# Sliding-window normalisation on eight cores: corrections moved behind the scans, accumulating stores moved behind the edge copies, two more chunks with one wide logarithm, and all numerator bands in fp32

## Chip, cores and metric

The kernel runs on all 8 cores of one Trainium2 chip. The batch of 16 images is split, two images to a core, and no core needs another's data. The metric is the device time of the slowest core in microseconds (us).

## What is computed

```python
x = x + conv(_gn(x), w_h, b_h, w_c, b_c, w_r1, b_r1, w_r2, b_r2, w_p, b_p)   # layer 0
x = x + ratio(_gn(x))                                                       # layer 1
# ratio, with WINDOW = (1, 5, 20):
s = box_sum(box_sum(x, 1, w0), 2, w1)              # 5 wide along the image row
num = box_sum(s * s, 3, w2)                        # 20 wide along the channels
d = box_sum(box_sum(box_sum(x * x, 1, w0), 2, w1), 3, w2)
denum = d * norm[None, :, :, None]                 # norm counts the pixels under the window
out = jnp.nan_to_num(num / denum, nan=FILL)
```

`x` is (16, 56, 56, 384) in fp32. `_gn` normalises over 32 groups of channels. Layer 0 mixes channels with three matrices and a small gate computed from channel means; layer 1 is the ratio above, added to its input.

## The kernel before

Channels lie on the 128 partitions in three tiles (KT = 3), pixels along the free dimension. An image has seven chunks of eight rows (448 pixels each), so a core has fourteen chunks; the code numbers them `done` = 0 to 13, and this text calls them D0 to D13. D0 to D6 are the first image, D7 to D13 the second.

Each engine has its own block and walks the same written list of items (ROUND_READ, ROUND_FOLD, ROUND_FIRST, ROUND_BOTH, ROUND_LAST, near line 518); an item makes an engine issue what that engine has for it, and an engine with nothing for it passes on. So the order of the words in these lists is the order of each in-order queue; there is no planner. A word is `what:chunk.tile`, with `@1` or `@2` for another image than the round's own.

- ROUND_FIRST projects the first image (layer 0): `project` is 16 matmuls into one of two PSUM banks (`L1434`), `keep` evicts them on ACT into `x1` (`L887`) and squares them for the statistics (`L892`).
- ROUND_BOTH projects the second image while the first one's ratio is computed. An iteration takes the ratio of chunk c and prepares chunk c+2.
- ROUND_LAST does the rest of the first image's ratio (D4 to D6) and all of the second's.

For the ratio of a chunk: `window` (DVE scans, `L1207`) makes the 5-wide sums; `fix` (DVE, `L1217`) corrects the cut windows at the row ends; `square` (ACT, `L902`) squares the normalised values; `energy` (DVE scans, `L1230`, and the scaling of cut windows, `L1238`) sums those; `ssq` (ACT, `L914`) squares the window sums. `edges` (`copy_edges`, `L643`) copies the few channels that a 20-wide box needs from the neighbour tile: four small DMAs, all on SP's queue for the first image, two on SP's and two on POOL's for the second. `edge` (DVE, `L1259`) splits these into high and low halves. `low` (DVE, `L1249`) writes what bf16 loses of the squared sums, for the numerator.

On TensorE `own_channels` multiplies by the band of ones inside a tile and `near_channels` (`L1332`) by the edge rows. The denominator uses one fp32 matmul with `band32` (`L1327`). The numerator of D0 to D5 uses two bf16 matmuls instead, with the high half (`L1322`) and the low half (`L1323`); that of D6 to D13 one fp32 matmul.

D0 to D6 go tile by tile: `tile` on PE makes one denominator (two banks, so it waits for the logarithm two tiles back) and one numerator, ACT makes Ln and Exp of the denominator (`L928`, `L931`), and `quotient` on DVE multiplies (`L1266`). D7 to D13 go by chunk: `dens` and `nums` on PE make three of each, `logs` makes one Ln and one Exp over all three banks (`L948`, `L951`), `ratio` multiplies (`L1278`). D13 alone splits these by tile again and adds `x1` (`L1282`), and SP stores it.

The other thirteen results are added in memory, by POOL: an accumulating DMA of 703.5 KB per chunk (`L753`, `L762`). Before the change it is issued at `quotient:c.2` or `ratio`, that is, where POOL comes to that word:

```python
elif what == "quotient" and n == KT - 1:
    pool.wait_ge(s_rat, KT * (done + 1))
    pool.wait_ge(s_st[c], 16 * i)
    pool.dma_start(out_v[i - 1, c], ratio(done), accum_op=ALU.add)...
elif what == "edges" and i == B:
    copy_edges(pool, i, c, EDGES[1::2], s_ep)
```

Waits to know: `keep` of the second image overwrites `x1`, so it waits for the first image's `window` scan of that tile and for `square`; `ssq` waits for `fix`; `edges` waits for `ssq` and for the scaling at the end of `energy`; `edge` waits for the copies; `tile:c` waits for `edge:c`; `window:c@2` waits for `keep:c`. `moments1`, `gather` and `norm1` make the second image's statistics, and nothing of D7 can be normalised before them. SP also issues ten shifted copies for a later chunk (`L591`) and the store of `x1` (`L707`) in each iteration, POOL six smaller shifted copies.

Of the kernel before, what the change touches and what calls it, by code (L numbers as in the profile page):

```python
# [1522 lines left out]
```

## Time and profile before

| what | value |
|---|---|
| time, median of 3 runs | 309.05 us (307.19, 309.05, 310.29) |
| the profiled execution, slowest core | 307.44 us |
| its span from first to last instruction (core 3) | 305.6 us |
| spans of the eight cores | 301.0 to 305.6 us |
| granted TensorE clock, mean by core | 0.954 to 0.975 |

A profile is one execution on the slowest core. Starts are microseconds from the start of the span. PE is TensorE's matmuls, DVE is VectorE, ACT is ScalarE, POOL is GpSimd, SP is SyncE; a queue's own entries are written SPq. Matmuls are pipelined, so the time from one start to the next tells what a matmul costs, and not its own duration. DMA issues are not counted as an engine's busy time on SP. PEclk is the share of the full TensorE clock that was granted.

### The profile page before, as it was taken

The numbers are of one execution on the slowest core, as the hardware profiler recorded it, in microseconds if no ns is written. First come the engines' busy times: TensorE is split into PE (matmuls) and PEld (weight loads), VectorE is DVE, ScalarE is ACT, GpSimd is POOL, SyncE is SP. The second block draws the span as 40 slices with busy tenths as digits, with TensorE's granted clock in tenths as the row PEclk, the third lists the DMA queues.
The fourth block names the chain that finished last, engine by engine and source line by source line (L and its number), as shares of the span: only waits on it lengthen the run. The fifth ranks groups of instructions, "written<-read, shape, count | busy, mean of one in ns | idle before, by whom it ended". The sixth has DMA issues, their size and how long they took to land.

```text
span 305.6 us, 4051 instructions; the slowest of 8 cores (301.0 to 305.6 us)
## 1 busy us (share of the span) xinstructions
PE 257.7 (84%) x1260; PEld 135.3 (44%) x1260; DVE 226.2 (74%) x445; ACT 198.5 (65%) x386; POOL 78.2 (26%) x133
## 2 busy tenths in 40 slices
PE   0087999899999999999999997987958678899960
PEld 0065566455555556645545443543523323444420
DVE  2668459558755836567989798989978869999760
ACT  3534243575656667559887768686677978999540
POOL 5934700033120316301232210411020214232210
PEclk9999559999999997999999999999997999999995
DMA  7999920557988163491347567266700639778793
GB/s 220 279 314 279 179 74 6 180 133 189 230 240 254 53 212 95 167 290 46 97 138 155 131 128 196 17 141 136 195 9 11 79 59 174 131 123 125 123 149 114
DMA packets 25138, 44.85 MB, mean 147 GB/s; under 512 B 5850, under 2 KB 19640, under 8 KB 25117
## 3 DMA queue, kind: packets, MB, share of 16 engines
q1 hardware_dynamic: 20109, 33.53, 37.8%
q0 software_dynamic: 5008, 11.07, 23.8%
q8 instruction: 10, 0.16, 0.3%
q14 instruction: 11, 0.09, 0.1%
HBM read 13.46 MB, written 19.45 MB: 108 GB/s over the span
## 4 chain that ended last, share of the span: by engine, by line
PE 29%; DVE 27%; issue 16%; DMA 11%; SPq 9%; ACT 5%; POOL 1%; DVEq 0%; ACTq 0%; POOLq 0%
PE ps_md L1434 21%; DVE sums L1230 7%; DMA stg<-in_xP 5%; SPq L643 4%; DMA edge<-sums 4%; DVE sums L1207 3%; DMA sh<-hl 2%; DVE hl L1230 2%; SPq L591 2%; PE ps_p L1377 2%; SPq L649 2%; DVE w L1266 1%; PE ps_md L1338 1%; DVE xin L1278 1%; DVE edge L1259 1%
## 5 line engine op out<-in xcount | busy, mean ns | idle before, releaser
L1434 PE MATMUL ps_md<-hl,w 128*128 128x448 f16 (+1 forms) x378 | 80.0, 356 | 1.4 <-DVE w L1165 1.4
L1434 PE MATMUL ps_md<-sh,w 128*128 128x448 f16 (+3 forms) x294 | 63.5, 355 | 2.0 <-ACT x L887 2.0
L591 POOL DMA_DIRECT2D sh<-hl x84 | 40.4, 492 | 90.3 <-PE ps_md L1434 74.9
L1434 PEld LDWEIGHTS ps_md<-hl,w 128*128 128x128 f16 x378 | 37.0, 99 | 38.0 <-DVE w L1165 2.7
L1434 PEld LDWEIGHTS ps_md<-sh,w 128*128 128x128 f16 (+1 forms) x294 | 28.5, 98 | 28.9 <-ACT x L887 2.6
L887 ACT ACTIVATE x<-ps_md,yb 128x448 f32<-128x448 f32 x42 | 26.4, 628 | 21.8 <-PE ps_md L1434 16.1
L1327 PE MATMUL ps_md<-sums,cst 128*128 128x448 f32 x60 | 27.6, 564 | 5.1 <-ACT stg L928 3.1
L1010 DVE BATCH_NORM_STATS2 st<-xin 128x6 f32<-128x448 f32 x27 | 15.1, 614 | 15.3 <-DMA xin<-in_xP 15.3
L1230 DVE TENSOR_TENSOR_SCAN sums<-xq 128x464 f32<-128x464 f32 x24 | 25.2, 1105 | 0.4 <-ACT xq L902 0.4
L892 ACT ACTIVATE squared<-x 128x448 bf16<-128x448 f32 x42 | 24.2, 577 | 1.3
L902 ACT ACTIVATE xq<-x,nb,rs 128x448 f32<-128x448 f32 x30 | 20.5, 747 | 0.0
L1207 DVE TENSOR_TENSOR_SCAN sums<-x 128x464 f32<-128x464 f32 x18 | 18.9, 1106 | 0.1
L914 ACT ACTIVATE sums<-sums,nb,rs 128x464 f32<-128x464 f32 x18 | 12.6, 762 | 8.5 <-DVE sums L1217 8.5
L1302 PE MATMUL ps_nums<-x 128*128 128x96 f32 x18 | 4.2, 427 | 16.5 <-DMA x<-in_w_r 16.5
L1259 DVE TENSOR_TENSOR edge<-edge 64x928 bf16<-64x928 f32 x10 | 12.0, 1196 | 7.3 <-DMA edge<-sums 7.2
L1327 PEld LDWEIGHTS ps_md<-sums,cst 128*128 128x128 f32 x60 | 11.2, 194 | 11.9 <-ACT stg L928 4.0
L1327 PE MATMUL ps_nums<-hl,cst 128*128 128x448 f32 x24 | 10.3, 552 | 4.2 <-DVE stg L1266 1.9
L868 ACT CAST hl<-xin 128x1344 f16<-128x1344 f32 x6 | 7.9, 1309 | 8.5 <-DMA xin<-in_xP 8.5
L1402 PE MATMUL ps_nums<-arena,xin 128*128 128x384 f16 (+1 forms) x72 | 12.6, 327 | 0.0
L1207 DVE TENSOR_TENSOR_SCAN arena<-x 128x464 f32<-128x464 f32 x12 | 12.5, 1103 | 0.0
L1327 PE MATMUL ps_nums<-sums,cst 128*128 128x448 f32 x24 | 10.2, 548 | 1.9 <-DVE stg L1278 1.2
L1327 PE MATMUL ps_md<-hl,cst 128*128 128x448 f32 x24 | 10.2, 546 | 1.4 <-ACT stg L928 1.3
(203 smaller groups left out, 448.6 us busy)
## 6 DMA issues: line engine op xcount, KB each, us to landing
out_xP<-x SPq DMA_DIRECT2D x13, 703.5 KB, 5.1
xin<-in_xP SPq DMA_DIRECT2D x9, 672.0 KB, 6.6
sh<-hl SPq DMA_DIRECT2D x84, 56.0 KB, 2.5
out_xP<-w POOLq DMA_DIRECT2D x5, 703.5 KB, 7.4
out_xP<-xin POOLq DMA_DIRECT2D x4, 703.5 KB, 7.3
out_xP<-stg POOLq DMA_DIRECT2D x4, 703.5 KB, 7.1
sums<-in_xP SPq DMA_DIRECT2D x4, 672.0 KB, 12.9
hl<-stg SPq DMA_DIRECT2D x3, 672.0 KB, 7.4
```

What stands on the lines that cost most here:

```text
L591: eng.dma_start(sh[row:row + EACH, SLOT[c], parts, 2:2 + CPX], hl[place:P:SHIFT_PERIOD, tiles, src_parts, a:a + CPX]).then_inc(ready[SLOT[ ...
L887: nc.scalar.activation(x1_rows(n, c), pixels(ps_m[m % 2][:, a:a + CPX]), ACT.Identity, bias=yb[:, n:n + 1], scale=1.0 / WS, accum_out=st1[ ...
L892: nc.scalar.activation(pixels(squared[:, :]), x1_rows(n, c), ACT.Square, accum_out=st1[:, n, 1, c:c + 1]).then_inc(s_st1, 1)
L902: nc.scalar.activation(rows_of(squares(done)[:, kt, :], LEAD), x1_rows(kt, c), ACT.Square, bias=nb1[:, kt:kt + 1], scale=rs1[:, kt:kt + 1] ...
L914: ins = nc.scalar.activation(buffer(done)[0][:, 0, kt, :], window_sums(done)[:, kt, :], ACT.Square, bias=nb5[:, kt:kt + 1], scale=rs1[:, k ...
L1010: ins = nc.vector.bn_stats(st0[:, kt, d, :], src[:, kt, :])
L1207: nc.vector.tensor_tensor_scan(window_sums(done)[:, kt, :], x1[:, c, kt, LEAD:ROW], x1[:, c, kt, 0:SLAB], 0.0, ALU.add, ALU.subtract).then ...
L1230: nc.vector.tensor_tensor_scan(buffer(done)[0][:, 1, kt, :], squares(done)[:, kt, LEAD:ROW], squares(done)[:, kt, 0:SLAB], 0.0, ALU.add, A ...
L1259: nc.vector.tensor_tensor(high(down), up, high(up), ALU.subtract).then_inc(s_el, 1)
L1327: nc.tensor.matmul(bank(done, n, q), k("band32"), windows(S[:, q, n, :]), start=True, stop=False)
L1402: last = nc.tensor.matmul(fold_ps[c % len(fold_ps)][0:rows_n, 0:C], left[:, t, lp, kt * P:kt * P + rows_n], wp16[:, t, rp, :], start=(e == ...
L1434: last = nc.tensor.matmul(ps_m[m % 2][:, 0:CPX + e], w16[0:k_rows, i, f, wpart, n * P:(n + 1) * P], rhs, start=(t == 0), stop=(t == len(te ...
```

## The change

- `low` is gone from every round, and with it the bf16 band: `own_channels` uses one fp32 matmul with `band32` for every numerator.
- In ROUND_BOTH `fix` moves directly behind the `window` scans (ahead of `square` and the quotients), and `ssq` moves behind the second `keep`. In the last two iterations `window:6`, `fix:6` and `square:6` come ahead of the second image's `window:5`, and `edge:5` moves to the end.
- The accumulating store gets an item of its own, `add`. In ROUND_BOTH it stands behind the last projection of the iteration, in ROUND_LAST behind `edges`.
- D5 and D6 are computed by chunk like D7 to D13 (`dens`, `nums`, `logs`, `ratio`). `edge:0` then stands behind `ratio:5@1`.
- For D13, `ahead` puts the first two own-channel denominators into two PSUM banks that are free by then, in front of `nums` of D12.

The diff, cut; the semaphore counts of `logs`, `ratio` and `nums` follow `logged()`:

```diff
-    put("band", box[0:P, 0:P], 1)
+    LAST = CHUNKS * B - 1
+    WIDE = END - 1
...
+        def den_bank(done, n):
+            if done == LAST:
+                return (ps_m[0], ps_p, ps_m[1])[n][:, 0:CPX]
+            return (ps_dens[:, n, :] if done >= WIDE else ps_den[(KT * done + n) % 2])[:, 0:CPX]
+        def logged(done, n):
+            if done < WIDE:
+                return KT * done + n
+            return KT * WIDE + done - WIDE + (n if done == LAST else min(n, 1))
...
         ROUND_BOTH = (
             "staged moments1 fold:0 fold:1 gather norm1 fold:2 fold:3 fold:4 fold:5 clear square:0 fix:0 project:0.0 keep:0.0 "
-            "ssq:0 energy:0 project:0.1 keep:0.1 edges:0 low:0 square:1 fix:1 project:0.2 keep:0.2 ssq:1 energy:1 edge:0 "
-            "edges:1 low:1 window:0@2 project:1.0 keep:1.0 project:1.1 keep:1.1 project:1.2 keep:1.2 window:1@2 edge:1",
+            "ssq:0 energy:0 project:0.1 keep:0.1 edges:0 square:1 fix:1 project:0.2 keep:0.2 ssq:1 energy:1 edge:0 "
+            "edges:1 window:0@2 project:1.0 keep:1.0 project:1.1 keep:1.1 project:1.2 keep:1.2 window:1@2 edge:1",
         ) + tuple(
-            f"tile:{c}.0 tile:{c}.1 tile:{c}.2 window:{c + 2} square:{c + 2} quotient:{c}.0 quotient:{c}.1 quotient:{c}.2 "
-            f"project:{c + 2}.0 keep:{c + 2}.0 fix:{c + 2} ssq:{c + 2} project:{c + 2}.1 energy:{c + 2} keep:{c + 2}.1 "
-            f"edges:{c + 2} project:{c + 2}.2 keep:{c + 2}.2 "
-            + f"low:{c + 2} " + (f"window:{END} square:{END} " if c == END - 3 else "")
-            + f"window:{c + 2}@2 edge:{c + 2}" for c in range(END - 2)) + (
-            f"project:{END}.0 keep:{END}.0 fix:{END} ssq:{END} project:{END}.1 energy:{END} keep:{END}.1 edges:{END} "
-            f"project:{END}.2 keep:{END}.2",)
+            f"tile:{c}.0 tile:{c}.1 tile:{c}.2 window:{c + 2} fix:{c + 2} square:{c + 2} quotient:{c}.0 quotient:{c}.1 "
+            f"quotient:{c}.2 project:{c + 2}.0 keep:{c + 2}.0 project:{c + 2}.1 keep:{c + 2}.1 ssq:{c + 2} energy:{c + 2} "
+            f"edges:{c + 2} project:{c + 2}.2 keep:{c + 2}.2 add:{c} "
+            + (f"window:{c + 2}@2 edge:{c + 2}" if c < END - 3 else f"window:{END} fix:{END} square:{END}")
+            for c in range(END - 2)) + (
+            f"project:{END}.0 keep:{END}.0 energy:{END} project:{END}.1 keep:{END}.1 ssq:{END} window:{END - 1}@2 "
+            f"project:{END}.2 keep:{END}.2 edge:{END - 1} edges:{END}",)
         A, Z = END - 2, END - 1
         ROUND_LAST = (
             f"moments1 tile:{A}.0@1 quotient:{A}.0@1 tile:{A}.1@1 gather norm1 fix:0 square:0 quotient:{A}.1@1 "
-            f"tile:{A}.2@1 ssq:0 energy:0 edge:{END}@1 quotient:{A}.2@1 edges:0 tile:{Z}.0@1 square:1 fix:1 "
-            f"tile:{Z}.1@1 quotient:{Z}.0@1 window:{END} quotient:{Z}.1@1 tile:{Z}.2@1 edge:0 quotient:{Z}.2@1 ssq:1 "
-            f"energy:1 edges:1 tile:{END}.0@1 quotient:{END}.0@1 tile:{END}.1@1 quotient:{END}.1@1 tile:{END}.2@1 "
-            f"quotient:{END}.2@1 fix:2 square:2",
-        ) + tuple(f"dens:{c} nums:{c} logs:{c} energy:{c + 2} edge:{c + 1} ssq:{c + 2} edges:{c + 2} ratio:{c} "
+            f"tile:{A}.2@1 ssq:0 energy:0 edges:0 quotient:{A}.2@1 edge:{END}@1 add:{A}@1 dens:{Z}@1 nums:{Z}@1 square:1 "
+            f"logs:{Z}@1 fix:1 window:{END} ratio:{Z}@1 edge:0 ssq:1 energy:1 edges:1 add:{Z}@1 dens:{END}@1 nums:{END}@1 "
+            f"logs:{END}@1 ratio:{END}@1 add:{END}@1 fix:2 square:2",
+        ) + tuple(f"dens:{c} " + (f"ahead:{END} " if c == END - 1 else "")
+                  + f"nums:{c} logs:{c} energy:{c + 2} edge:{c + 1} ssq:{c + 2} edges:{c + 2} ratio:{c} add:{c} "
                   f"fix:{c + 3} square:{c + 3}" for c in range(CHUNKS))
...
-                elif what == "quotient" and n == KT - 1:
+                elif what == "edges" and i == B:
+                    copy_edges(pool, i, c, EDGES[1::2], s_ep)
+                elif what == "add" and CHUNKS * (i - 1) + c < LAST:
                     done = CHUNKS * (i - 1) + c
                     pool.wait_ge(s_rat, KT * (done + 1))
                     pool.wait_ge(s_st[c], 16 * i)
-                    pool.dma_start(out_v[i - 1, c], ratio(done), accum_op=ALU.add).then_inc(s_acc[done % len(ratios)], 16)
-                elif what == "edges" and i == B:
-                    copy_edges(pool, i, c, EDGES[1::2], s_ep)
-                elif what == "ratio" and c < CHUNKS - 1:
-                    done = CHUNKS * (i - 1) + c
-                    pool.wait_ge(s_st[c], 16 * i)
-                    pool.wait_ge(s_rat, GM + KT * (c + 1))
                     pool.dma_start(out_v[i - 1, c], ratio(done), accum_op=ALU.add).then_inc(s_acc[done % len(ratios)], 16)
                 elif what == "read" and i < 0:
...
-                elif what == "low":
-                    done = CHUNKS * (i - 1) + c
-                    dve.wait_ge(s_sq, done + 1)
-                    dve.wait_ge(s_fl, NF * B)
-                    S = buffer(done)[0][:, 0, :, :].rearrange("p t n -> p (t n)")
-                    nc.vector.tensor_tensor(low[done % 2].rearrange("p t n -> p (t n)"), S, high(S),
-                                            ALU.subtract).then_inc(s_lo, 1)
...
-                if done < CHUNKS - 1 and q == 0:
-                    nc.tensor.matmul(bank(done, n, q), k16("band"), windows(high(S[:, q, n, :])), start=True, stop=False)
-                    nc.tensor.matmul(bank(done, n, q), k16("band"), windows(low[done % 2][:, n, :]), start=False,
-                                     stop=False)
-                else:
-                    nc.tensor.matmul(bank(done, n, q), k("band32"), windows(S[:, q, n, :]), start=True, stop=False)
+                nc.tensor.matmul(bank(done, n, q), k("band32"), windows(S[:, q, n, :]), start=True, stop=False)
...
+                    if done == WIDE:
                         pe.wait_ge(s_me, GM * B)
-                    pe.wait_ge(s_ln, GM + c)
-                    for n in range(KT):
-                        own_channels(done, n, 1)
-                    pe.wait_ge(s_el, done + 1)
-                    for n in range(KT):
-                        near_channels(done, n, 1)
+                    if done < LAST:
+                        pe.wait_ge(s_ln, logged(done, 0))
+                        for n in range(KT):
+                            own_channels(done, n, 1)
+                        pe.wait_ge(s_el, done + 1)
+                        for n in range(KT):
+                            near_channels(done, n, 1)
+                    else:
+                        pe.wait_ge(s_el, done + 1)
+                        for n in range(KT - 1):
+                            near_channels(done, n, 1)
+                        pe.wait_ge(s_ln, logged(done, 0))
+                        own_channels(done, KT - 1, 1)
+                        near_channels(done, KT - 1, 1)
+                elif what == "ahead":
+                    pe.wait_ge(s_tap, LAST + 1)
+                    for n in range(KT - 1):
+                        own_channels(LAST, n, 1)
```

## Rows read from the trace of the kernel before

**Rows 1.** The page: busy time, share of span and instructions by engine.
```profile
PE 257.7 (84%) x1260; PEld 135.3 (44%) x1260; DVE 226.2 (74%) x445; ACT 198.5 (65%) x386; POOL 78.2 (26%) x133
```

**Rows 2.** Waits from 152 to 223 us, by engine: total, times, longest.
```profile
PE ps_md L1434 <- ACT x L887: 2.0, 1, 2.0
...
ACT sums L914 <- DVE sums L1217: 8.5, 4, 2.3
```

**Rows 3.** The chain that ended last, ROUND_BOTH: start, us, what.
```profile
169.59 4.11 DMA edge<-sums
...
178.10 1.58 DVE xin L1266 x3
...
179.92 3.07 DVE sums L1230 x3
...
186.35 2.51 DMA edge<-sums
```

**Rows 4.** Timeline of DVE, 152 to 224 us: start, us, instruction, idle before.
```profile
173.73 1.19 DVE L1259 TENSOR_TENSOR edge<-edge 64x928 bf16<-64x928 f32 x1 [2.19 <-DMA edge<-sums]
174.95 3.16 DVE L1207 TENSOR_TENSOR_SCAN sums<-x 128x464 f32<-128x464 f32 x3
...
183.26 1.60 DVE L1249 TENSOR_TENSOR w<-sums 128x1392 bf16<-128x1392 f32 x1
...
205.57 3.16 DVE L1207 TENSOR_TENSOR_SCAN sums<-x 128x464 f32<-128x464 f32 x3
```

**Rows 5.** Timeline of PE, one tile of ROUND_BOTH, and the last projection.
```profile
166.40 0.91 PE L1327 MATMUL ps_md<-sums,cst 128*128 128x448 f32 x2
167.16 0.37 PE L1332 MATMUL ps_md<-edge,one 102*128 102x448 bf16 x1
167.36 0.37 PE L1322 MATMUL ps_nums<-sums,one 128*128 128x448 bf16 x1
...
167.76 0.37 PE L1332 MATMUL ps_nums<-edge,one 102*128 102x448 bf16 x1
...
180.21 0.92 PE L1327 MATMUL ps_md<-sums,cst 128*128 128x448 f32 x2
...
222.46 0.91 PE L1327 MATMUL ps_md<-sums,cst 128*128 128x448 f32 x2
```

**Rows 6.** Timeline of DVE in ROUND_LAST, 226 to 300 us.
```profile
227.98 0.20 DVE L1171 TENSOR_REDUCE mp<-st 128x6 f32<-128x42 f32 x1 [1.37 <-ACT squared L892]
...
246.70 1.19 DVE L1259 TENSOR_TENSOR sh<-sh 64x928 bf16<-64x928 f32 x1 [3.74 <-DMA sh<-hl]
...
248.46 3.15 DVE L1230 TENSOR_TENSOR_SCAN sums<-xq 128x464 f32<-128x464 f32 x3
```

**Rows 7.** POOL's queue from 236 us, timeline.
```profile
238.89 0.86 POOL L753 DMA_DIRECT2D out_xP<-xin  x1 [14.13 <-DVE xin L1266]
239.66 1.29 POOL L643 DMA_DIRECT2D sh<-hl  x2
```

**Rows 8.** The DMA view, 236 to 248 us: queue's share; issues, KB, us to landing.
```profile
q0 software_dynamic: 208, 0.79, 45.9%
...
out_xP<-xin POOLq DMA_DIRECT2D x1, 703.5 KB, 7.2
...
sh<-hl POOLq DMA_DIRECT2D x1, 36.2 KB, 6.5
```

**Rows 9.** The windows view: stretch, length, busy PE, PEld, DVE, ACT, POOL, PEclk.
```profile
226.00:229.00 3.00, 0.16 (x6) 0.17 (x7) 1.27 (x7) 2.94 (x9) 0.00 (x0) 1.00 0.05 13
229.00:232.60 3.60, 3.60 (x15) 1.66 (x12) 2.60 (x16) 1.86 (x6) 0.00 (x0) 0.59 0.13 28
```

**Rows 10.** Timeline of ACT in ROUND_LAST: the Ln of `tile:4.2`.
```profile
234.30 0.62 ACT L928 ACTIVATE xin<-ps_md,tinyc 128x448 f32<-128x448 f32 x1
```

**Rows 11.** Timeline of PE, the end: nums of D12, dens of D13, nums of D13.
```profile
286.76 2.49 PE L1327 MATMUL ps_nums<-sums,cst 128*128 128x448 f32 x6 [0.62 <-DVE stg L1278]
...
292.58 0.92 PE L1327 MATMUL ps_nums<-sums,cst 128*128 128x448 f32 x2
```

More of the change, by code:

```diff
@@ L551, in build @@
             f"moments1 tile:{A}.0@1 quotient:{A}.0@1 tile:{A}.1@1 gather norm1 fix:0 square:0 quotient:{A}.1@1 "
-            f"tile:{A}.2@1 ssq:0 energy:0 edge:{END}@1 quotient:{A}.2@1 edges:0 tile:{Z}.0@1 square:1 fix:1 "
-            f"tile:{Z}.1@1 quotient:{Z}.0@1 window:{END} quotient:{Z}.1@1 tile:{Z}.2@1 edge:0 quotient:{Z}.2@1 ssq:1 "
-            f"energy:1 edges:1 tile:{END}.0@1 quotient:{END}.0@1 tile:{END}.1@1 quotient:{END}.1@1 tile:{END}.2@1 "
-            f"quotient:{END}.2@1 fix:2 square:2",
-        ) + tuple(f"dens:{c} nums:{c} logs:{c} energy:{c + 2} edge:{c + 1} ssq:{c + 2} edges:{c + 2} ratio:{c} "
+            f"tile:{A}.2@1 ssq:0 energy:0 edges:0 quotient:{A}.2@1 edge:{END}@1 add:{A}@1 dens:{Z}@1 nums:{Z}@1 square:1 "
[3 more added lines that the diff above has]
+                  + f"nums:{c} logs:{c} energy:{c + 2} edge:{c + 1} ssq:{c + 2} edges:{c + 2} ratio:{c} add:{c} "
                   f"fix:{c + 3} square:{c + 3}" for c in range(CHUNKS))
-        BY_CHUNK = ("low", "square", "window", "fix", "ssq", "energy", "edges", "edge", "tile", "quotient", "dens", "nums", "logs", "ratio")
+        BY_CHUNK = ("add", "ahead", "square", "window", "fix", "ssq", "energy", "edges", "edge", "tile", "quotient", "dens", "nums", "logs", "ratio")
         def items(words, i):
@@ L673, in _ @@
             sp.dma_start(cst[:, small:], blob[:, small:]).then_inc(s_big, 16)
-            load_ones("band", f"edge{KT - 1}", s_edge)
+            load_ones("edge0", f"edge{KT - 1}", s_edge)
             def do(it, i):
@@ L696, in do @@
                     copy_edges(sp, i, c, EDGES if i < B else EDGES[0::2], s_e)
-                elif what == "ratio" and c == CHUNKS - 1:
+                elif what == "ratio" and CHUNKS * (i - 1) + c == LAST:
                     for kt in range(KT):
@@ L927, in do @@
                     r = ratio_tile(done, n)
-                    nc.scalar.activation(r, pixels(ps_den[m % 2][:, 0:CPX]), ACT.Ln, bias=tinyc[:, :],
+                    nc.scalar.activation(r, pixels(den_bank(done, n)), ACT.Ln, bias=tinyc[:, :],
                                          scale=float(WINDOW_W)).then_inc(s_ln, 1)
@@ L936, in do @@
                     act.wait_ge(s_acc[done % len(ratios)], 16 * (done // len(ratios)))
-                    if c == CHUNKS - 1:
+                    if done == LAST:
                         for n in range(KT):
@@ L1471, in do @@
                     pe.wait_ge(s_sq, done + 1)
-                    pe.wait_ge(s_rat, GM + KT * c)
-                    if c == CHUNKS - 1:
+                    pe.wait_ge(s_rat, KT * done)
+                    if done == LAST:
                         for n in range(KT):
```

34 lines of the change are left out of this document (13 added, 21 removed).

## The prediction

> **What bounds the kernel now.** The page's busy shares come first [rows 1]: PE 84%, DVE 74%, ACT 65%. No engine is full over the whole span, so the stage has to be read. The change touches nothing ahead of 140 us that costs time; what follows is ROUND_BOTH (to about 222 us) and ROUND_LAST.
>
> In ROUND_BOTH the waits come next [rows 2]: ACT stands 8.5 us, four times 2.1, for DVE's `fix` in front of `ssq`, and PE stands for ACT. The chain of waits [rows 3] tells what everyone waits for in the end. It runs through DVE's quotient and energy scans, SP's four edge copies, their landing, `edge` and the next `window`. DVE's timeline [rows 4] gives its pace: window scans start at 174.95 and, two iterations on, at 205.57, so 15.3 us each. PE needs less: from 166.40 to 180.21 it ran without a stop, 13.81 us an iteration [rows 5]. From 180.21 to the end of the last projection (222.46) there are two iterations and one more chunk of projections. A tile is 0.76 + 0.20 + 0.40 + 0.21 = 1.57, three are 4.7, so a chunk's projections are 13.81 - 4.7 = 9.1, and the work is 2 x 13.81 + 9.1 = 36.7 of 42.25 us: PE stood 5.5 us there.
>
> In ROUND_LAST, DVE's timeline [rows 6] shows two holes: 1.37 us in front of `moments1` at 227.98 (the last `keep` came late) and 3.74 us in front of `edge:0` at 246.70. POOL's queue tells why [rows 7]: the store of D4 was issued at 238.89 and only then, at 239.66, the edge copies of D7. The DMA view has both [rows 8]: the store landed after 7.2 us, the copy after 6.5, that is with the store. Behind these holes DVE is nearly always busy to the end.
>
> **The change, part by part.** All is set against the profiled execution, 307.44 us with a span of 305.6; the median of the runs shown lies 1.6 us above it.
>
> *No `low`.* Six instructions of 1.6 us [rows 4], 9.6 us of DVE. They stand between `energy` and `edge`, where DVE waits for the copies anyway (2.19 us at 173.73, behind `low` and a window scan). For the four in the iterations DVE will wait that much longer. The two of the first word list stand ahead of `edge:1`, which is held by SP: its four copies come behind ten shifted copies and a store on that queue, and stay there. I count 0 for all six. If that cover were gone they would be worth up to 1.6 us an iteration.
>
> *The numerator in fp32.* Two bf16 matmuls take 167.76 - 167.36 = 0.40 us of PE, one fp32 0.76 [rows 5]: +0.36 for each of 3 x 6 tiles, 6.5 us in all: D0 to D3 in ROUND_BOTH (4.3 us, an iteration becomes 14.9 us), D4 and D5 in ROUND_LAST, where PE waits for others. Bounds per iteration: 0 (PE idle covers it) to 1.1.
>
> *`fix` behind the scans, `ssq` behind the second `keep`.* `fix` comes 1.6 us earlier, as the quotients no longer precede it, and ACT evicts a second bank before `ssq`. So ACT's 2.1 us waits go, the logarithms start sooner, and PE's 5.5 us of stall go. PE then ends its last projection at 222.46 - 5.5 + 4 x 1.07 = 221.2. What is late next is DVE's own loop, which keeps its length: window 3.07 (as energy's three scans), `fix` 0.24 (179.92 - 179.68), quotient 1.58, energy 3.07, 3.4 us to the start of the last copy's flight (186.35 - 182.99), the flight 2.5 to 4.1, `edge` 1.2: 15.1 to 16.7 [rows 3, 6]. The store of a chunk now goes out behind POOL's shifted copies rather than with the edge copies, so I take the short flight mostly, and put the fourth iteration's window scan at 205.0 (bounds 203.8 and 205.6) against 205.57.
>
> *From there to `moments1`.* DVE has: window 3.07, fix 0.24, quotient 1.58, energy with scaling 3.34, `window:6` 3.07, fix 0.24, energy:6 3.34, `window:5@2` 3.07, `edge:5` 1.2: 19.15, with gaps 19.4, so 224.4. ACT's last `keep` needs one eviction and one squaring behind PE's end, an estimated 2 us, so 223.2, and no longer decides. `moments1` moves from 227.98 to 224.4: **-3.6 us**.
>
> *Adding stores behind edge copies, `edge:0` behind `ratio:5`.* From `moments1` to energy:1 DVE took 20.5 us (227.98 to 248.46) [rows 6]. The same instructions stay, six multiplications among them. The 3.74 us go: the copies of D7 are issued when `ssq:0` is done, ahead of the store, and `edge:0` comes some 6 us later. A 0.4 us wait for the first quotient goes too. New is a wait at `ratio:5`. D5 by chunk needs three denominator banks, so `dens:5` waits for the Ln of `tile:4.2`, which started 6.3 us behind `moments1` [rows 6, 10], so 230.7, and ended 0.6 later: 231.4. `dens` or `nums` takes 2.9 us (292.58 - 286.76 = 5.8 for one of each) [rows 11]. PE idles 3.5 us before it, and after 3.0 us of idling the granted clock was 0.59 for 3.6 us, mostly at the lower level of 1.2 GHz [rows 9]; I add 1.9 us (bounds 0 and 2.9). `nums:5` ends at 231.4 + 2.9 + 1.9 + 2.9 = 239.1. DVE reaches `ratio:5` at 224.4 + 20.5 - 3.74 - 0.4 less `ratio` and `edge` (2.9) = 237.9, and waits 1.2. So energy:1 starts at 241.9 instead of 248.46: **-6.6 us** in all so far. From there the order is the old one, DVE bound.
>
> *Queueing of stores.* The stores of D5 and D6 now stand back to back on POOL, about 246.5 and 247.5, and the copies of D9 come behind both, near 252.4. One store with its copies held the 16 engines for 0.459 x 12 = 5.5 us [rows 8]. Two, the first landing after 7.2 us, are through by 246.5 + 7.2 + 5.5 = 259.2 at worst; DVE wants D9's rows at 257.1. Bounds 0 and 2.5, I take **+1.4**, because the data may move while the next descriptors are written. The page "DMA: Bandwidth & Descriptors" of the Trainium skill (section "Queues, rings and completion order") says that an engine consumes one ring in order and goes round between rings. The 6.5 us of a copy behind a store [rows 8] agree. The same page (section "Anatomy of one DMA — SWDGE (gpsimd) path") has a fit of 2.0 us plus bytes over 436 GB/s, by which a store would be an estimated 3.7 us, both would be through before 252.4 and the +1.4 would be 0. The row has 7.2, and the row goes into the sum.
>
> *Wide logarithms, `ahead`.* ACT is not what DVE waits for there, so I count 0 for the first. At the end, `nums` of D13 could not begin before `dens` of D13 behind `nums` of D12 [rows 11]. Two of its matmuls now stand ahead and delay `nums` of D12 by 0.9, so `ratio` of D12 ends at 286.76 + 0.9 + 2.9 + 1.65 = 292.2, and `nums` of D13 starts there instead of at 292.58: **-0.4** (bounds -0.4 and +0.5).
>
> **Sum:** -6.6 + 1.4 - 0.4 = -5.6. The profiled execution's 307.44 becomes 301.8, the median's 309.05 becomes 303.4.
>
> **Rivals.** *A. The queue of stores decides.* The copies of D9 wait the full 2.5 us and the next chunk's again, since each store holds the queue for most of DVE's 6.6 us per chunk. For it: the 6.5 us copy. Against it: later copies of the same kind landed in time behind stores that were issued earlier. Price +1.1 to +3: 305.5.
>
> *B. A new wait at `ratio:5` and `ratio:6` takes the place of `edge:0`'s.* By chunk nothing overlaps `dens:5`, `logs:5` and `nums:5`, and at the lower clock each `dens` or `nums` takes 5.8. If both ran whole at the lower level they would take 5.8 more, of which the sum has 1.9: +3.9. For it: the granted clock of 0.59 after 3 us of idling. Against it: it came back within 3.6 us. 307.3, within 1%.
>
> *C. PE becomes the bound, slower.* If the flight of the copies or `keep` still holds PE, so that its 5.5 us of stall stay, the 6.5 us of fp32 come on top on a full engine: the last projection ends at 222.46 + 4.3 = 226.8, `keep` 2 us later, `moments1` at 228.8, +0.8 instead of -3.6; less the 4.1 of `edge:0` and the quotient, with the 1.2 at `ratio:5`, B's 3.9, A's 2.5 and the end's -0.4: +3.9, 313. It decides from the point where PE's stalls from 152 us to its last projection stay above 5 us. Against it: ACT's four waits have their cause removed.
>
> *D. The holes go and no queue forms*, neither the clock's nor the stores': -6.6 - 1.2 - 0.4 = -8.2, 300.9.
>
> **How the numbers follow.** Forecast 0.47 (its own range 302 to 305), A 0.17, B 0.16, C 0.10, D 0.10. The range takes D's 300.9 less half a spread of the runs shown (1.5) and B's 307.3 plus 1.2: 299.5 to 308.5; C lies outside. About 1% can be told from no change, so faster is below 306.0: forecast, D and most of A, 0.69. Same is B with the rest of A, 0.21; slower 0.10.
>
> **What would show it.** Right: no ACT wait for `fix`; PE without a stop of over 1 us from 152 to 221; `moments1` near 224.4; no DVE wait at `edge:0`, but 1 us at `ratio:5`; energy:1 near 242; a DVE wait of 1 to 2 us at the edge of D9. Wrong: window scans of the iterations over 15.5 us apart, a `moments1` behind 227, a store that lands over 9 us after its issue, or a PE clock under 0.9 in ROUND_BOTH, where it is now full.

## The result and the profile after

The changed kernel took 315.06 us in the median against 309.05, ratio 1.019 (95% interval 1.011 to 1.027). It is slower, where 303.4 and "faster" were forecast. Its profiled execution took 314.01 us, its span on core 7 312.2 (before: 305.6 on core 3). On some chips one half ran at a lower TensorE clock in many executions, and for e6 to e9 cores 0 to 3 did so in nearly all; every comparison here, the 1.019 too, leaves those executions or those cores out, and only the median 315.06 has one of them in it.

The page's busy line, against [rows 1]: PE has 9.8 us more (6.5 by the forecast for fp32; the rest goes with the lower clock shown below), DVE 8.8 less (`low` is gone). Busy time says nothing of the loss.

```profile
PE 267.5 (86%) x1260; PEld 140.1 (45%) x1260; DVE 217.4 (70%) x439; ACT 198.1 (63%) x378; POOL 78.6 (25%) x133
```

The waits view from 152 to 223 us (total, times, longest), against [rows 2]. ACT's four waits for `fix` are gone, and PE's stops are 3.2 us in one piece. DVE stands 15.7 us for the edge copies in their place.

```profile
DVE edge L1253 <- DMA edge<-sums: 15.7, 4, 5.5
...
ACT x L889 <- DVE sums L1209: 9.0, 2, 6.2
...
PE ps_md L1422 <- ACT x L889: 3.2, 1, 3.2
```

DVE's timeline of ROUND_BOTH (start, us, instruction, idle before), against [rows 4]. The window scans behind the edges start at 173.91, 191.55 and 209.86, 18 us apart instead of 15.3. The edges of D3 and D4 wait 4.82 and 5.50.

```profile
172.67 1.21 DVE L1253 TENSOR_TENSOR edge<-edge 64x928 bf16<-64x928 f32 x1 [2.45 <-DMA edge<-sums]
173.91 3.16 DVE L1209 TENSOR_TENSOR_SCAN sums<-x 128x464 f32<-128x464 f32 x3
...
190.33 1.19 DVE L1253 TENSOR_TENSOR edge<-edge 64x928 bf16<-64x928 f32 x1 [4.82 <-DMA edge<-sums]
191.55 2.14 DVE L1209 TENSOR_TENSOR_SCAN sums<-x 128x464 f32<-128x464 f32 x2
...
208.65 1.18 DVE L1253 TENSOR_TENSOR edge<-edge 64x928 bf16<-64x928 f32 x1 [5.50 <-DMA edge<-sums]
209.86 3.15 DVE L1209 TENSOR_TENSOR_SCAN sums<-x 128x464 f32<-128x464 f32 x3
```

Why they wait stands in two queues. POOL's timeline, after: the stores of D0 and D2 now come behind six shifted copies, and these stood 12.01 and 14.52 us for PE.

```profile
167.72 2.86 POOL L599 DMA_DIRECT2D sh<-hl  x6 [12.01 <-PE ps_md L1422]
170.57 0.94 POOL L764 DMA_DIRECT2D out_xP<-w  x1
179.32 0.87 POOL L764 DMA_DIRECT2D out_xP<-xin  x1 [7.81 <-DVE xin L1260]
...
197.49 2.92 POOL L599 DMA_DIRECT2D sh<-hl  x6 [14.52 <-PE ps_md L1422]
200.41 0.95 POOL L764 DMA_DIRECT2D out_xP<-stg  x1
```

The same queue before: these two stores were issued at 163.60 and 195.15, ahead of the shifted copies.

```profile
163.60 0.93 POOL L753 DMA_DIRECT2D out_xP<-w  x1 [7.41 <-DVE w L1266]
167.13 2.89 POOL L591 DMA_DIRECT2D sh<-hl  x6 [2.60 <-PE ps_md L1434]
...
195.15 0.88 POOL L753 DMA_DIRECT2D out_xP<-stg  x1 [14.26 <-DVE stg L1266]
```

SP's queue, after: the four copies of D3 and those of D4.

```profile
182.54 3.69 SPq L651 DMA_DIRECT2D edge<-sums  x4
186.35 0.54 SPq L715 DMA_DIRECT2D out_xP<-x  x1
200.17 3.30 SPq L651 DMA_DIRECT2D edge<-sums  x4
```

D4's is a direct hit: copies from 200.17, the store of D2 at 200.41; that store lands 7.4 us later, at 207.8, and `edge` starts at 208.65. The chain view names the flight of the copy that `edge` waited for, at D3 and at D4:

```profile
185.44 4.86 DMA edge<-sums
...
202.69 5.94 DMA edge<-sums
```

The same two flights took 2.51 [rows 3] and 3.21 us before. At D3 it is, as I read the views, a pile-up. The store of D0 went out 7 us late, into SP's ten shifted copies; the store of `x1` and that of D1 came on top. The DMA view from 176 to 192 us (KB each, us to landing), after; in the same view of before the two had 4.4 and 7.6.

```profile
out_xP<-x SPq DMA_DIRECT2D x2, 703.5 KB, 7.0
out_xP<-xin POOLq DMA_DIRECT2D x1, 703.5 KB, 10.2
```

D1's store lands at 179.32 + 10.2 = 189.5, and D3's `edge` starts at 190.33. How much of D3's wait is due to each of these transfers, no run separates.

In ROUND_LAST, DVE's timeline against [rows 6]: no wait at `moments1`, none at `edge:0` (246.88), 2.17 us at `ratio:5`, and 5.57 us at D9's edge, which waited for nothing before.

```profile
229.57 0.20 DVE L1173 TENSOR_REDUCE mp<-st 128x6 f32<-128x42 f32 x1
...
245.16 1.69 DVE L1273 SCALAR_TENSOR_TENSOR stg<-ps_nums,stg 128x448 f32<-128x448 f32 x3 [2.17 <-PE ps_nums L1320]
246.88 1.19 DVE L1253 TENSOR_TENSOR sh<-sh 64x928 bf16<-64x928 f32 x1
...
269.07 1.19 DVE L1253 TENSOR_TENSOR edge<-edge 64x928 bf16<-64x928 f32 x1 [5.57 <-DMA edge<-sums]
```

POOL's queue there, against [rows 7]: the stores of D5 and D6 within 0.6 us, and D9's copies behind both.

```profile
253.38 1.02 POOL L764 DMA_DIRECT2D out_xP<-stg  x1
253.98 1.32 POOL L764 DMA_DIRECT2D out_xP<-w  x1
259.35 1.19 POOL L651 DMA_DIRECT2D edge<-sums  x2 [4.05 <-ACT sums L916]
```

The DMA view of after, 252 to 270 us, against [rows 8]: the stores' queue takes 89.9% of the engines, and D6's store needs 14.2 us.

```profile
q0 software_dynamic: 551, 2.30, 89.9%
...
out_xP<-stg POOLq DMA_DIRECT2D x1, 703.5 KB, 10.0
out_xP<-w POOLq DMA_DIRECT2D x1, 703.5 KB, 14.2
```

In the same view from 258 to 271 us stand D9's copies alone: 8.9 and 9.0 us to landing, beside 6.5 in [rows 8].

```profile
edge<-sums POOLq DMA_DIRECT2D x1, 36.2 KB, 8.9
...
edge<-sums POOLq DMA_DIRECT2D x1, 32.6 KB, 9.0
```

The windows view against [rows 9] (busy PE, PEld, DVE, ACT, POOL, PEclk, DMA share): after each hole of PE the granted clock is low, 0.50 and 0.62, then 0.56.

```profile
236.00:241.90 5.90, 5.74 (x10) 2.60 (x11) 5.80 (x11) 4.55 (x8) 2.19 (x3) 0.50 0.13 23
...
264.90:270.30 5.40, 3.60 (x6) 1.30 (x6) 1.20 (x2) 5.20 (x7) 1.14 (x2) 0.62 0.93 177
270.30:277.20 6.90, 6.38 (x12) 2.65 (x13) 6.50 (x11) 5.46 (x7) 0.98 (x2) 0.56 0.63 77
```

The first of these holes in PE's timeline, 3.38 us ahead of `dens:5`:

```profile
236.16 4.82 PE L1315 MATMUL ps_md<-sums,cst 128*128 128x448 f32 x6 [3.38 <-ACT xin L930]
```

Against the profiled execution of before: up to `moments1` +1.59 (227.98 to 229.57); from there to energy:1 -1.94 (20.48 to 18.54); from energy:1 to D9's edge +5.56 (263.86 - 248.46 = 15.40; 269.07 - 248.11 = 20.96); behind it to the end +1.39 (41.74 to 43.13). The sum is 6.6, the difference of the spans. The last +1.39 is the wait at D13's edge (2.00 to 3.41) and about 0.6 at the lower clock behind D9, less 0.6 at the end.

### The profile page after: what moved, and what is told of

The parts are those of the page before. It is cut to its first block, busy times and chain, and to the rows that moved or that the text cites. A ratio compares the mean times of both kernels' runs of the same rounds, so it can differ in the third digit from the quotient of the medians.

```text
span 312.2 us, 4026 instructions; the slowest of 8 cores (305.8 to 312.2 us)
## 1 busy us (share of the span) xinstructions
PE 267.5 (86%) x1260; PEld 140.1 (45%) x1260; DVE 217.4 (70%) x439; ACT 198.1 (63%) x378; POOL 78.6 (25%) x133
## 4 chain that ended last, share of the span: by engine, by line
PE 47%; DVE 17%; DMA 12%; ACT 9%; issue 6%; SPq 5%; POOL 0%; DVEq 0%; ACTq 0%; POOLq 0%
PE ps_md L1422 30%; DMA edge<-sums 7%; PE ps_md L1315 5%; PE ps_nums L1315 5%; DMA one<-in_ones 5%; ACT sums L916 3%; SPq L657 2%; DVE sums L1209 2%; PE ps_p L1365 2%; DVE sums L1232 2%; DVE hl L1209 2%; SPq L651 2%; PE ps_md L1320 1%; ACT w L851 1%; ACT sh L904 1%
## 5 line engine op out<-in xcount | busy, mean ns | idle before, releaser
L1422 PE MATMUL ps_md<-sh,w 128*128 128x448 f16 (+3 forms) x294 | 65.3, 363 | 3.2 <-ACT x L889 3.2
L889 ACT ACTIVATE x<-ps_md,yb 128x448 f32<-128x448 f32 x42 | 26.5, 630 | 30.1 <-PE ps_md L1422 20.8
L1315 PE MATMUL ps_md<-sums,cst 128*128 128x448 f32 x58 | 28.9, 607 | 5.2 <-ACT xin L930 3.4
L1315 PE MATMUL ps_nums<-sums,cst 128*128 128x448 f32 x60 | 28.7, 584 | 1.2 <-DVE stg L1273 0.5
L1012 DVE BATCH_NORM_STATS2 st<-xin 128x6 f32<-128x448 f32 x27 | 15.1, 614 | 16.6 <-DMA xin<-in_xP 16.6
L1315 PEld LDWEIGHTS ps_nums<-sums,cst 128*128 128x128 f32 x60 | 12.2, 208 | 12.7 <-issue 12.3
L1320 PE MATMUL ps_md<-edge,one 102*128 102x448 bf16 x29 | 10.5, 410 | 2.7 <-DVE edge L1253 2.7
## 6 DMA issues: line engine op xcount, KB each, us to landing
out_xP<-x SPq DMA_DIRECT2D x13, 703.5 KB, 5.8
out_xP<-w POOLq DMA_DIRECT2D x5, 703.5 KB, 7.5
out_xP<-xin POOLq DMA_DIRECT2D x4, 703.5 KB, 8.7
out_xP<-stg POOLq DMA_DIRECT2D x4, 703.5 KB, 7.6
```

What stands on the lines that cost most here:

```text
L889: nc.scalar.activation(x1_rows(n, c), pixels(ps_m[m % 2][:, a:a + CPX]), ACT.Identity, bias=yb[:, n:n + 1], scale=1.0 / WS, accum_out=st1[ ...
L1012: ins = nc.vector.bn_stats(st0[:, kt, d, :], src[:, kt, :])
L1315: nc.tensor.matmul(bank(done, n, q), k("band32"), windows(S[:, q, n, :]), start=True, stop=False)
L1320: nc.tensor.matmul(bank(done, n, q), k16(f"edge{n}")[0:EDGE_K, :], windows(high(edges[0:EDGE_K, q, :])), start=False, stop=True).then_inc( ...
L1422: last = nc.tensor.matmul(ps_m[m % 2][:, 0:CPX + e], w16[0:k_rows, i, f, wpart, n * P:(n + 1) * P], rhs, start=(t == 0), stop=(t == len(te ...
```

## The experiments

Theory S: the two new places of the stores, and nothing else, make it slower. Its main rival: TensorE, with fp32 numerators, has become the bound. The table has, for each kernel, means over the cores (from each core's DVE timeline, us): the start of `moments1`, the time to it from the start of D4's `edge`, the time from it to D8's `edge`, and the idle time ahead of four edges.

| kernel | cores | `moments1` | D4 to it | it to D8 | D3 | D4 | D7 | D9 |
|---|---|---|---|---|---|---|---|---|
| before | 8 | 226.2 | 23.6 | 28.8 | 1.0 | 0.9 | 3.2 | 0 |
| after | 8 | 228.6 | 20.9 | 26.4 | 4.7 | 5.5 | 0 | 4.7 |
| e1 | 8 | 224.2 | 20.9 | 26.6 | 2.6 | 2.4 | 0 | 3.8 |
| e2 | 8 | 228.6 | 20.9 | 26.2 | 4.9 | 5.3 | 0 | 0 |
| e3 | 6 | 224.0 | 20.9 | 26.0 | 2.6 | 2.5 | 0 | 0 |
| e4 | 4 | 223.3 | 20.9 | 26.8 | 2.5 | 2.0 | 0 | 0 |
| e5 | 8 | 229.9 | 20.9 | 26.5 | 2.5 | 5.3 | 0 | 3.5 |
| e6 | 4 | 223.3 | 20.9 | 25.7 | 2.6 | 2.4 | 0 | 0 |
| e7 | 8 | 229.9 | 21.0 | 32.6 | 4.0 | 5.0 | 0.8 | 0 |
| e8 | 4 | 224.0 | 22.1 | 28.3 | 2.5 | 2.6 | 2.8 | 0.1 |
| e9 | 8 | 227.1 | 23.6 | 25.8 | 1.0 | 0.9 | 0 | 0 |
| e10 | 8 | 223.8 | 20.9 | 26.2 | 2.6 | 2.5 | 0 | 0 |
| e11 | 4 | 228.7 | 23.6 | 28.6 | 1.7 | 3.0 | 3.0 | 0 |
| e12 | 8 | 222.5 | 20.8 | 26.4 | 2.5 | 2.4 | 0 | 0 |
| e13 | 8 | 223.9 | 22.1 | 26.6 | 2.5 | 2.5 | 0 | 0 |

**e1, the stores of ROUND_BOTH put back.**

```diff
-... quotient:{c}.2 project:{c + 2}.0 ... keep:{c + 2}.2 add:{c} ...
+... quotient:{c}.2 add:{c} project:{c + 2}.0 ... keep:{c + 2}.2 ...
```

> Changed kernel (315.06 us, ratio to before 1.019), with the accumulating stores of D0 to D3 issued again right behind the third quotient. Theory S (stores in flight hold the edge copies): the waits of 4.8 and 5.5 us in front of the edges of D3 and D4 fall below 2.7, moments1 moves from 229.6 to about 224.5, and the time falls by 4 to 5 us, to 310 (ratio 1.00 to 1.007). Theory F (the fp32 numerators hold TensorE and all that waits for it): the stores do not matter, the time stays at 315 (ratio 1.015 to 1.025).

D3's and D4's waits fell from 4.7 and 5.5 to 2.6 and 2.4, and `moments1` came 4.4 us sooner. D9's wait stayed. One comparable time: 309.26, beside 305.95 of the kernel before, 1.011; that is a little above the 1.000 to 1.007 expected.

**e3, also D5's store ahead of the edges of D8.**

```diff
-... ratio:{Z}@1 edge:0 ssq:1 energy:1 edges:1 add:{Z}@1 ...
+... ratio:{Z}@1 add:{Z}@1 edge:0 ssq:1 energy:1 edges:1 ...
```

> As the last, and in ROUND_LAST the store of D5 goes out right behind ratio:5, ahead of the edge copies of D8, so that the stores of D5 and D6 no longer stand back to back. Theory S: the 5.6 us wait at the edge of D9 goes as well, the time falls by 4 to 5 more, to 305 (ratio 0.98 to 0.99). Theory F: 315 (ratio 1.015 to 1.025).

D9's wait is gone on every core read, and two comparable times were 301.93 and 302.78 beside 305.95. e10 is the same kernel, measured for an interval.

> The changed kernel with the stores of D0 to D3 straight behind the last quotient and the store of D5 straight behind ratio:5, once more, for an interval. Theory S (only the places of the stores were wrong): 0.980 to 0.993 of the kernel before; waits at the edges of D3 and D4 2.0 to 3.3 us, none over 0.5 us at the edge of D9, moments1 at 223 to 225 on most cores. Rival N (the earlier 302 us came of a chip that was disturbed in other runs): 0.995 to 1.005.

Ratio 0.988 (0.984 to 0.992), median of the comparable runs 302.87. `moments1` stood at 220.6 to 226.7, more spread over the cores than expected. Five stores moved within the lists turn 1.019 into 0.988, each ratio taken against the kernel before on its own chip. DVE's timeline of e10, core 5: the edges of D3, D4, `moments1`, `ratio:5`, `edge:0`, D9's edge.

```profile
187.58 1.20 DVE L1253 TENSOR_TENSOR edge<-edge 64x928 bf16<-64x928 f32 x1 [2.46 <-DMA edge<-sums]
...
202.44 1.20 DVE L1253 TENSOR_TENSOR edge<-edge 64x928 bf16<-64x928 f32 x1 [2.02 <-DMA edge<-sums]
...
223.39 0.20 DVE L1173 TENSOR_REDUCE mp<-st 128x6 f32<-128x42 f32 x1
...
237.14 1.69 DVE L1273 SCALAR_TENSOR_TENSOR stg<-ps_nums,stg 128x448 f32<-128x448 f32 x3 [0.32 <-ACT stg L953]
238.86 1.20 DVE L1253 TENSOR_TENSOR sh<-sh 64x928 bf16<-64x928 f32 x1
...
255.50 1.20 DVE L1253 TENSOR_TENSOR edge<-edge 64x928 bf16<-64x928 f32 x1
```

**e2, D5's store alone** (e3's edit on the changed kernel).

> The changed kernel with the store of D5 alone moved ahead of the edges of D8. Theory S with two separate causes: the wait at the edge of D9 (3.3 to 5.9 us) falls below 1 us, the waits at D3 and D4 stay at 4 to 6 us and moments1 at 226 to 231; 0.995 to 1.010 of the kernel before. Rival L (one cause: the late stores of ROUND_BOTH push everything behind them into each other): the wait at D9 stays over 2.5 us and the time at 1.01 to 1.025.

306.51 beside 306.44 and 306.48: no difference left. The two causes are separate, as S has it: D9's wait gone, those of D3 and D4 unchanged. DVE's timeline of core 5, D4's edge and D9's:

```profile
209.11 1.18 DVE L1253 TENSOR_TENSOR edge<-edge 64x928 bf16<-64x928 f32 x1 [6.26 <-DMA edge<-sums]
...
262.95 1.20 DVE L1253 TENSOR_TENSOR edge<-edge 64x928 bf16<-64x928 f32 x1 [0.23 <-DMA edge<-sums]
```

**e11, the late stores alone, in the kernel before.**

```diff
-f"low:{c + 2} " + ...
+f"low:{c + 2} add:{c} " + ...
```

> The kernel before with one edit of the change: the stores of D0 to D3 behind the last projection of their iteration. Theory S: the waits at the edges of D3 and D4 grow from 0.5 to 1.6 us to 2.5 to 5, moments1 moves 1.5 to 4 us back (mean of the cores 228 to 230), 1.005 to 1.015 of the kernel before. Rival I (the late store hurts only together with the fp32 numerators and the new order of fix): waits within 0.7 us of before, 0.997 to 1.003.

310.87 beside 306.44 and 306.48: 1.014. On the four comparable cores `moments1` is 2.5 us late; D4's wait is 4.22, 3.50, 3.76 and 0.69. D3's wait grew beyond 1.5 on one core only (to 3.15), where S expected 2.5 to 5; on the core with 0.69 the long wait, 3.50, stands at D2. So the place of the stores alone costs this, in the old order and with `low`, at whichever edge a store meets the copies.

**e4, small stores in the changed kernel** (those of D0 to D6 write 16 of their columns).

```diff
+part = slice(0, 16) if done < CHUNKS else slice(None)
-pool.dma_start(out_v[i - 1, c], ratio(done), accum_op=ALU.add)...
+pool.dma_start(out_v[i - 1, c][:, :, part], ratio(done)[:, :, part], accum_op=ALU.add)...
```

> Changed kernel, with the accumulating stores of D0 to D6 cut to 16 of 469 columns of each channel tile, so the first image's result is not added to the output beyond those. Theory S: no wait over 2.7 us at an edge up to D10, window scans 14.9 to 15.3 us apart, time 302 to 304 (ratio 0.975 to 0.985). Theory F: 312 to 315 (ratio over 1.01).

With the late places kept and the bytes gone, the waits are those of e3. It is the traffic of the stores, and not POOL's order as such. The spans of these four cores were 296.6 to 300.7.

**e5, cheap numerators** (one bf16 matmul for D0 to D5; the low halves of the sums are left out).

```diff
+if done < CHUNKS - 1 and q == 0:
+    nc.tensor.matmul(bank(done, n, q), k16("band"), windows(high(S[:, q, n, :])), start=True, stop=False)
```

> Changed kernel, with the numerator of D0 to D5 made by one bf16 matmul with the high halves, so the low halves of the box sums are left out; TensorE has 18 x 0.56 = 10 us less than with fp32. Theory F: the time falls by 6 us or more, to 309 or less (ratio below 1.0). Theory S: TensorE waits longer instead, the edge waits of D3, D4 and D9 stay over 3.4 us, time 312 to 316 (ratio 1.01 to 1.025).

313.94 and 315.59, 1.029 of the kernel before, `moments1` at 229.9. The long waits are at D2 and D4 (4.5 to 6.2 us); S expected D3 and not D2. About 10 us less work on PE (from 150 to 310 us on core 7 it is busy 128.7 us, after 138.8) make nothing faster. TensorE is not the bound.

**e8, fp32 numerators and no `low` in the kernel before.**

```diff
-if done < CHUNKS - 1 and q == 0:
-    ...
+nc.tensor.matmul(bank(done, n, q), k("band32"), windows(S[:, q, n, :]), start=True, stop=False)
```

> The kernel before, with fp32 numerators for D0 to D5 and without low, nothing else. Theory S: TensorE's 6.5 us more and VectorE's 9.6 us less both fall into waits that are there already; 306 to 311 (ratio 0.99 to 1.007). Theory F: 313 or more (ratio over 1.012).

On cores 4 to 7 the slowest span was 302.5 beside 304.0 (medians), 0.995, as S expected. In the iterations `low`'s time turns into waiting at the edge (1.0 to 2.5) and the pace stays (15.2 us, before 15.1). Behind D4's edge nothing covered the last `low`: 23.6 becomes 22.1.

**e9, D4's store behind D7's copies in the kernel before.**

```diff
-... edges:0 tile:{Z}.0@1 ...
+... edges:0 add:{A}@1 tile:{Z}.0@1 ...
```

> The kernel before, with only the store of D4 moved behind the edge copies of D7 on POOL's queue. If the 3.7 us wait at edge:0 was the queue behind that store, it falls below 1 and the time falls by 2.5 to 3.5 us, to 306 (ratio 0.988 to 0.992). If the copies of D7 take that long anyway, nothing moves (ratio 0.997 to 1.003).

`edge:0` waits for nothing on any core, and D8's edge comes 3.0 us nearer to `moments1`. So [rows 7, 8] were read rightly. But on cores 4 to 7 the slowest span was 303.8 beside 304.0 (medians) and the mean span 300.8 beside 301.9: about 1 us of the 3.0 at most reached the end, where 2.5 to 3.5 were expected. Behind D8's edge the profiled execution took 48.8 us, the kernel before 47.9 (means over the cores); 0.7 of that is a longer wait at D13's edge (2.9 beside 2.2).

**e7, all copies on SP's queue** (changed kernel; POOL issues stores alone).

```diff
-copy_edges(sp, i, c, EDGES if i < B else EDGES[0::2], s_e)
-copy_edges(pool, i, c, EDGES[1::2], s_ep)
+copy_edges(sp, i, c, EDGES, s_e)
+copy_edges(pool, i, c, (), s_ep)
```

> Changed kernel, with all four edge copies of a second-image chunk on SP's queue; POOL keeps the waits but issues no copy, so its stores stay where they are, those of D5 and D6 back to back. If the copies wait because they stand behind the stores in POOL's own ring, the 5.6 us wait at the edge of D9 falls below 2 and the time falls by 4 us, to 311. If stores in flight hold any copy, whatever its queue, the wait stays over 4 us and the time at 315.

On cores 4 to 7 the slowest span was 316.8 beside 304.0 (medians), 1.042, more than either theory expected. The wait does not vanish; it is at D8's edge now, 4.7 to 5.9 us on all cores, and 3.8 to 5.1 at D11's. DVE's timeline of core 2, D8's edge:

```profile
265.25 1.18 DVE L1252 TENSOR_TENSOR edge<-edge 64x928 bf16<-64x928 f32 x1 [5.02 <-DMA edge<-sums]
```

SP's copies and POOL's stores share no queue, and yet the copies wait, as they did at D4. SP's own longer issue is in this time too, so e7 doesn't price the sharing by itself.

**e6, TensorE kept busy ahead of `dens:5`** (e3 with 14 matmuls of a constant).

```diff
 pe.wait_ge(s_me, GM * B)
+keep_busy(14, one16)
```

> The version with both stores moved (e3), with 14 matmuls of constants on TensorE between the last tile of D4 and the denominators of D5, where TensorE stood 3.4 us and then ran at a granted clock of 0.50. If the clock costs what the prediction said (1.9 us at ratio:5): the wait of 2.2 us in front of ratio:5 falls below 1, edge:0 follows moments1 by about 15.5 us instead of 17, and the time is 1 to 2 us under e3's. If it does not: the wait stays at 2 and the time at e3's.

On cores 4 to 7 the wait at `ratio:5` is 0.31, where e3 and e10 had 0.31 to 2.16 and the changed kernel 0.31 to 2.17. The first six matmuls of `dens:5` take 2.5 us there, against the 4.82 shown above. D8's edge comes 0.2 to 0.5 us nearer to `moments1` in the mean. On cores 4 to 7 the slowest span was 299.6 beside 304.0 (medians), 0.985, about e3's gain. So the clock's price in the time stays too small to be told from none.

**e12, `fix` and `ssq` back where they stood** (on e10).

```diff
-window:{c + 2} fix:{c + 2} square:{c + 2} ... keep:{c + 2}.0 project:{c + 2}.1 keep:{c + 2}.1 ssq:{c + 2} energy:{c + 2}
+window:{c + 2} square:{c + 2} ... keep:{c + 2}.0 fix:{c + 2} ssq:{c + 2} project:{c + 2}.1 energy:{c + 2} keep:{c + 2}.1
```

> As e10, with fix and ssq in ROUND_BOTH back where they stood before (fix behind the first keep, energy ahead of the second keep). Theory P (the new order takes PE's stalls away, as predicted): ACT waits for fix again, PE stalls over 2 us in all between 152 us and its last projection, moments1 1.5 to 4 us later than in e10, 0.990 to 1.003 of the kernel before. Rival V (DVE's loop with the flight of the copies sets the pace in either order): moments1 within 1 us of e10, and the time within 0.4 per cent of it.

Ratio 0.983 (0.977 to 0.988), `moments1` 1.3 us sooner than e10. My theory P falls; V's bounds (1 us, 0.4 per cent) are missed too, by a little and to the good side. ACT's waits for `fix` are back, and PE hardly stops (waits view, core 5):

```profile
ACT sums L916 <- DVE sums L1219: 7.3, 4, 2.3
...
PE ps_md L1422 <- ACT x L889: 1.2, 1, 1.2
```

**e13, on e12 also the last two iterations in the old order; e15, e12 once more beside it.**

```diff
-            + (f"window:{c + 2}@2 edge:{c + 2}" if c < END - 3 else f"window:{END} fix:{END} square:{END}")
-            f"project:{END}.0 keep:{END}.0 energy:{END} project:{END}.1 keep:{END}.1 ssq:{END} window:{END - 1}@2 "
-            f"project:{END}.2 keep:{END}.2 edge:{END - 1} edges:{END}",)
+            + (f"window:{END} square:{END} " if c == END - 3 else "") + f"window:{c + 2}@2 edge:{c + 2}"
+            f"project:{END}.0 keep:{END}.0 fix:{END} ssq:{END} project:{END}.1 energy:{END} keep:{END}.1 edges:{END} "
+            f"project:{END}.2 keep:{END}.2",)
```

> As e12, and with the last two iterations of ROUND_BOTH in the order of the kernel before (fix and ssq of D6 behind the first keep of its projection, the second image's last window ahead of that projection). Theory T (what brings moments1 forward is the place of D6's work, not fix behind the scans): from the edge of D4 to moments1 22.0 to 24 us as in the kernel before, against 20.8 in e12, so moments1 1.5 to 3 us later and 0.988 to 1.000 of the kernel before. Rival U (it is low's absence and the wider band, which e12 has as well): 20.8 us stay, and the time of e12.

> The kernel of e12 once more, beside e13 and e14 on one chip: 0.977 to 0.988 of the kernel before; 20.8 us from the edge of D4 to moments1; 1.8 to 4.7 us of waiting at the edge of D13.

e13: 0.992 (0.989 to 0.995), 22.1 us from D4's edge to `moments1`; e15: 0.988 (0.983 to 0.994), 20.8 us. The place of D6's work is worth 1.3 us there. The remaining 1.5 of before's 23.6 is the last `low` (e8). The times alone don't tell e13 from e15.

**e14, D10's store behind D13's copies** (on e12).

```diff
-                  + f"nums:{c} ... edges:{c + 2} ratio:{c} add:{c} "
+                  + f"nums:{c} ... edges:{c + 2} "
+                  + (f"add:{END - 3} " if c == END - 2 else "") + f"ratio:{c} " + (f"add:{c} " if c != END - 3 else "")
```

> As e12, with the store of D10 behind the edge copies of D13 (next to the store of D11) and not ahead of them. Theory S (a copy lands with the store that is in flight when it is issued): the wait at the edge of D13 falls from 1.8 to 4.7 us to under 1.8, and the end comes 0.5 to 2.5 us sooner on most cores, 0.975 to 0.985 of the kernel before. Rival W (D13's wait is the plain flight of a copy with SP's issues, with nothing to gain): wait and time as in e15, or later by up to 2 us, because two stores are then back to back ahead of the last one.

0.996 (0.992 to 1.000), slower than e15. D13's wait stays (2.7 beside 2.9): its copies on POOL land after 2.3 and 2.5 us with no store in flight, so it is their plain flight and issue. And a new wait appears, since D13 uses D10's buffer: its first `ratio` waits 1.9 us (core 1) and 3.6 us (core 5) for ACT's logarithm, which waits for that store. S does not reach this far.

## Why the prediction was wrong, point by point

**The step that failed: "The store of a chunk now goes out behind POOL's shifted copies rather than with the edge copies, so I take the short flight mostly ..."** It is the opposite. Behind the shifted copies means behind their wait for PE, and for D2 that is just when SP issues D4's copies (200.41 beside 200.17). The flight became 4.86 us (D3) and 5.94 (D4), past the 2.5 to 4.1 of the bounds. The fourth iteration's window scan, put at 205.0, came at 209.86, and `moments1` 5.2 us behind its forecast. e1 and e11 show the price: 4.4 us of `moments1` in the changed kernel, 2.5 in the kernel before. It could have been read before: POOL's shifted copies of the third iteration ended at 199.7 and SP's edge copies began at 198.60 in that trace.

**The mis-sized term: the queueing of stores, +1.4, bounds 0 to 2.5.** The mechanism was right and the price 5.57. I let D5's store land after the 7.2 us of a store alone, and added the engine time of the second. Back to back they took 10.0 and 14.2; from D5's issue to D6's landing 253.98 + 14.2 - 253.38 = 14.8 us, where my worst case had 7.2 + 5.5 = 12.7, which is 2.1 more on the 2.1 that this case makes DVE wait (259.2 - 257.1). The issue was 0.7 later against DVE's work than I put it (energy:1 stood 6.2 behind the forecast, D5's store 6.9), and `edge` starts 0.9 behind the landing: 2.1 + 2.1 + 0.7 + 0.9 = 5.8, beside 5.57. A clock of 0.56 to 0.62 came with the hole.

The fit that the Trainium skill gives for POOL's DMAs (page "DMA: Bandwidth & Descriptors", section "Anatomy of one DMA — SWDGE (gpsimd) path") gives an estimated 3.7 us for such a store. No accumulating store of 703.5 KB landed in under 6.1 us in any run.

**`fix` behind the scans, -3.6 at `moments1`.** The time from the window scan to `moments1` was forecast as 19.4 and measured as 19.7 (209.86 to 229.57), so that list of work held, without a last `low` in it. But the reason for the loop was wrong: with `fix` in its old place ACT waits 7.3 us again and PE stops as little (e12), so it was not ACT's waits that stopped PE, and the pace stays too. The chain through DVE's loop and the flight [rows 3] sets it, 15.1 to 15.5 us from edge to edge in every kernel of the table with full stores issued early. What gave was the last `low` (1.5 us, where I counted 0 for all six; for those in the iterations 0 was right) and the place of D6's work (1.3).

**The fp32 numerator** costs PE 0.36 a tile as forecast: tiles start 14.87 us apart from iteration to iteration (forecast 14.9). PE is not the bound (e5).

**`edge:0` and `ratio:5`.** The 3.74 us went, on every core, and e9 gives the cause its own run, though there at most about 1 us of it reached the end. The wait at `ratio:5` was 2.17 (forecast 1.2), and 0.31 to 2.17 over the cores: with a clock of 0.50 the price was near the upper end of the 0 to 2.9 for the clock.

**The end.** `nums` of D13 and what follows gained 0.6 (forecast 0.4): 16.39 from D13's edge to the end beside 16.99. The longer wait at D13's edge, +1.41, was in no term; with both stores moved it is 2.7 in the mean (e10), beside 2.2 before and 3.5 after, and e14 did not remove it. No run takes `ahead` or the wide logarithms out by themselves.

**The rivals.** A named the right mechanism at too small a price and in one of the two places. B's wait came at about a quarter of its +3.9 (2.17 at `ratio:5`, where the sum had 1.2), since only `dens:5` ran at the lower clock and `nums:5` did not. C gave the right sign and size (313) by luck: its point, PE's stops above 5 us, was not reached (3.2). All four signs of "wrong" were seen: scans 18 us apart, `moments1` at 229.57, landings of 10 to 14 us, and a clock of 0.89 from 212 to 225.5 us.

Of the 12.2 us between the forecast 301.8 and the measured 314.01, 5.2 stand at `moments1`, 1.0 between it and energy:1, 4.2 at D9's edge and 1.8 behind it.

With both stores moved the time comes near the forecast 0.982: 0.988 (e10), 0.983 and 0.988 (e12 and the same kernel again, e15). That it does is partly luck, since the last `low` and the place of D6's work gave what the forecast had put down to ACT's waits.

## What to carry to other kernels

Before a bulk transfer is moved, write down when it will be issued, with every wait that stands ahead of it in its new queue, and lay its landing over the small copies that the critical engine waits for, whichever queue these are on. Two bulk stores that were spread should stay spread; their landings are not priced by one store alone. And a wait that a change removes is worth only what the pace-setting loop gains: ask what else holds that loop, as with ACT's 8.5 us here, before counting it.
